# First attention of an attention-and-experts kernel: eight block preparations on ScalarE, returned rows added by GpSimd, projected rows taken ahead of row sums

## The chip, the cores and the metric

The kernel runs on one core of a Trainium2 chip. The metric is the device time of one execution in microseconds (us). The kernel before was timed in three runs: 1667.65, 1666.0 and 1662.63 us, median 1666.0 us. A profiled execution of it, a run of its own, took 1657.97 us.

## The reference

The input x has 64 sequences of 64 tokens of 256 features (4096 tokens). Two residual steps follow each other:

```python
x = x + attention1(moe1(x, cond), Wq, Wk, Wv, Wo, rel_emb)
x = x + moe2(attention2(x, ...), ...)
```

- moe1: a router picks 2 of 8 experts for every token, and two shared experts run for all tokens. The routed results of a token are added to its shared result.
- attention1: 16 heads of 16 features inside each sequence, with a bias by relative position, softmax over 64 keys, and an output projection. Its sum with x is the residual, and the mean and variance of each row are needed by the layer norm of attention2.
- attention2 (16 heads of 64, one key and value pair shared by all heads, a causal mask and an extra null key) and moe2 (8 of 64 experts) come later and are not touched by the change.

All of it is in 32-bit floats.

## The kernel before, in words

The kernel has three programs one after the other: the first experts (lines to 953), the two attentions (`attentions()`, one program of which the first attention is the first half on every engine), and the experts of the second mixture (`slot_experts()`). Each engine has a hand-written list of instructions, and semaphores order them across engines. Within an engine the order is the program's order: an instruction that waits holds everything behind it.

**Slots.** The first attention takes tiles of 128 tokens (two sequences), n = 0 to 31. Four tiles are a block (8 blocks). `slots()` calls a body for n = 0 to 34, and each engine's `slot(n)` works on several tiles at once, so that a tile passes through over four slots:

- TensorE (`tensor_program`), slot n: scores of tile n (L1082), the first "item" of the slot, transposes of the probabilities of tile n-2 (L1092), output projection of tile n-3 (L1116), the other items, attention outputs of tile n-2 (L1108). The outputs of a tile wait for `added`, which VectorE raises when it has taken the projected rows of the tile before (they share a bank).
- VectorE (`vector_program`), slot n: addition of the returned rows of one tile (L1246, L1248; slots 2 to 17), scores plus bias (L1233), row maxima (L1240) of tile n, row sums and their reciprocal of tile n-1 (L1252, L1254), its items, then the projected rows of tile n-3 (L1261) and their statistics (L1263, L1265).
- GpSimd (`gpsimd_program`), slot n: in the second and third slot of a block the keys laid apart for the next block (L243), then the shift by the maxima of tile n (L1029), then the normalization of tile n-1 (L1035), which waits for VectorE's reciprocal.
- ScalarE (`scalar_program`), slot n: exponentials of tile n-1 (L1177), its first item, transposed probabilities out of PSUM (L1182), its other items, outputs out of PSUM (L1188).
- SyncE (`sync_program`): loads of the residual rows, loads of returned rows (L1016, two tiles at a time into one of two buffers), and the fills of a later table (L1020), in order, each wait holding what is behind it.

**Items.** A block's preparation is eight items, spread over the four slots of the block before it: items 0, 1, 2 in the first slot (t = 0), 3, 4 in the second, 5, 6 in the third, 7 in the fourth. Items 0 and 1 transpose the block's rows (L207) into hT, 2 and 3 make the keys and 4 and 5 the queries (L213), 6 and 7 the values (L220). Each item is matmuls on TensorE and then a copy out of PSUM. TensorE starts item k only when item k-1 has been copied (`item_out`). ScalarE copies items 0 and 2 to 6 (L1159, L1162, L1165, L1172), VectorE items 1 (L1219) and 7 (L1227). In the last block (slots 28 to 31) twelve items of the second attention take their place, and VectorE copies every second one of these (L2012, L2016, L2020); the change leaves these with the engines that have them.

**Returned rows.** The routed results of moe1 for the second half of the tokens (16 tiles) come back from memory here, two rows for a token. They are added to `acc` before the block's item 0 reads it.

The order on VectorE, the only lines that are needed beside the printed functions:

```python
if 0 <= n - RETURNED_FROM < NT // 2:
    add_rows(n - RETURNED_FROM)
if live(n):
    add_bias(n); maxima(n)
if live(n - 1):
    row_sums(n - 1)
for k in items:
    item(k)
if live(n - 3):
    projected(n - 3)
```

Of the kernel before, what the change touches and what calls it, by code (L numbers as in the profile page):

```python
# [114 lines left out]
def build(nc, x, xT, condT, cond, bias2, mask, w1gate, w1up, w1down, wtT, wgT,  # L115
# [3 lines left out]
    with ctx:  # L119
# [836 lines left out]
        def attention1(ph, flat, later):  # L956
# [38 lines left out]
            def live(n):  # L995
                return 0 <= n < NT

            RETURNED_FROM = 2
            FILLS = [0, 6, 6, 6, 6, 6, 5, 5]

            def sync_program(sp):
                xv = x.rearrange("(t p) d -> p t d", p=P)
                assert sum(FILLS) == NBLK // 8
                filled = 0
                for b in range(NB):
                    if b >= 2:
                        sp.wait_ge(added, (b - 1) * TPB)
                    sp.dma_start(xres[:, b % 2], xv[:, b * TPB:(b + 1) * TPB, :]).then_inc(res_in[b % 2], 16)
                    if b == 0:
                        for w in range(YR):  # L1010
                            sp.wait_ge(y1_out[w], returned(w, NG1))
                    if b < 4:
                        for w in range(2):
                            sp.wait_ge(added1, 4 + 2 * max(0, 4 * b + 2 * w - 2))
                            own = slice(b * TPB + 2 * w, b * TPB + 2 * w + 2)
                            sp.dma_start(got[:, w], y1_tiles[1][:, own]).then_inc(got1_in[w], 16)  # L1016
                    if b == 0:
                        later.load(sp)
                    for g in range(filled, filled + FILLS[b]):
                        sp.dma_start(slots8[g], pad_row.unsqueeze(1).to_broadcast([P, 8, ROW])).then_inc(padded, 16)  # L1020
                    filled += FILLS[b]
                sp.wait_ge(padded, (NBLK + EB) // 8 * 16)
                sp.wait_ge(o_ps, NT)

            def gpsimd_program(pool):
                def shift(n):
                    q = sc[:, n % TPB]
                    pool.wait_ge(s_max, n + 1)
                    pool.tensor_tensor(q, q, mx[:, n % TPB].unsqueeze(2).to_broadcast([P, H1, S]),  # L1029
                                       ALU.subtract).then_inc(s_sh, 1)  # L1030

                def normalize(n):
                    q = sc[:, n % TPB]
                    pool.wait_ge(r_ready, n + 1)
                    pool.tensor_tensor(q, q, rs[:, n % TPB].unsqueeze(2).to_broadcast([P, H1, S]),  # L1035
                                       ALU.mult).then_inc(p_ready, 1)

                for w in range(YR):
                    pool.wait_ge(y1_out[w], returned(w, NG1))
                pool.memset(wide[:, 4096:8192], 0.0).then_inc(v_zero, 1)  # L1040
                later.pool_constants(pool)

                def slot(n, items):
                    b, t = n // TPB, n % TPB
                    if t in (1, 2) and b + 1 < NB:
                        keys_apart(pool, b + 1, t - 1)
                    if live(n):
                        shift(n)
                    if live(n - 1):
                        normalize(n - 1)  # L1050
                    if n == TPB:
                        later.causal_bias(pool)
                slots(slot)

            def tensor_program(pe):
                def item(k):

                    b, i = k // ITEMS, k % ITEMS
                    pe.wait_ge(item_out, k)
                    bank = item_bank(k)  # L1060
                    if k >= LATER:
                        later.item_pe(pe, k - LATER, ps[:, 1, :]).then_inc(item_ps, 1)
                    elif i < 2:
                        if b >= NB // 2:
                            pe.wait_ge(added1, b + 1 if b < 4 else 4 + 2 * (b - 3) * TPB)
                        rows_item(pe, b, i, bank)
                    elif i < 6:
                        keys_queries_item(pe, i, bank)
                    else:
                        values_item(pe, i - 6, bank)  # L1070
# [76 lines left out]
            def scalar_program(act):  # L1147
                def item(k):
                    b, i = k // ITEMS, k % ITEMS
                    if k >= LATER:  # L1150
                        if later.on_act(k - LATER):
                            act.wait_ge(item_ps, k + 1)
                            later.item_act(act, k - LATER, ps[:, 1, :]).then_inc(item_out, 1)
                        return
                    if i in (1, 7):
                        return
                    act.wait_ge(item_ps, k + 1)
                    if i == 0:
                        act.copy(hT[:, 0, :], item_bank(k)).then_inc(item_out, 1)  # L1159
                    elif i < 4:  # L1160
                        wait(act, kpd_ready, (b - 1) * C + i - 1)
                        act.copy(kT[:, i - 2, :], item_bank(k)).then_inc(item_out, 1)  # L1162
                    elif i < 6:
                        wait(act, s_ps, (b - 1) * TPB)
                        act.activation(qT[:, b % 2, i - 4, :], item_bank(k), ACT.Copy, scale=DK1 ** -0.5  # L1165
                                       ).then_inc(item_out, 1)
                    else:
                        if b == 0:
                            act.wait_ge(v_zero, 1)
                        wait(act, o_ps, (b - 1) * TPB)  # L1170
                        for dst, src in value_parts(b, 0):
                            last = act.copy(dst, src)  # L1172
                        last.then_inc(item_out, 1)

# [13 lines left out]
                    act.copy(oT[:, n % 2].rearrange("p c q -> p (c q)"), ps[:, 0, 0:C * P]).then_inc(oT_sb, 1)  # L1188

                item(6)  # L1190

                def slot(n, items):
                    if n == KNOWN + 3:
                        act.wait_ge(dev_eps, 1)
                        act.activation(dev[:, 0:KNOWN], dev[:, 0:KNOWN], ACT.Sqrt).then_inc(dev_rooted, 1)
                    if n == 2 * TPB:
                        later.act_constants(act)
                    if live(n - 1):
                        exponential(n - 1)
                    for k in items[:1]:  # L1200
                        item(k)
                    if live(n - 2):
                        transposed_p(n - 2)
                    for k in items[1:]:
                        item(k)
                    if live(n - 2):
                        output(n - 2)
# [2 lines left out]
            def vector_program(dve):  # L1210
                def item(k):
                    b, i = k // ITEMS, k % ITEMS
                    if k >= LATER:
                        if not later.on_act(k - LATER):
                            dve.wait_ge(item_ps, k + 1)
                            later.item_dve(dve, k - LATER, ps[:, 1, :]).then_inc(item_out, 1)
                    elif i == 1:
                        dve.wait_ge(item_ps, k + 1)
                        dve.tensor_copy(hT[:, 1, :], item_bank(k)).then_inc(item_out, 1)  # L1219
                    elif i == 7:  # L1220
                        dve.wait_ge(item_ps, k + 1)
                        if b == 0:
                            dve.wait_ge(v_zero, 1)
                            dve.wait_ge(item_out, k)
                        wait(dve, o_ps, (b - 1) * TPB)
                        for dst, src in value_parts(b, 1):
                            last = dve.tensor_copy(dst, src)  # L1227
                        last.then_inc(item_out, 1)

                def add_bias(n):  # L1230
                    dve.wait_ge(s_ps, n + 1)
# [6 lines left out]
                def maxima(n):  # L1238
                    dve.wait_ge(s_add, n + 1)
                    dve.tensor_reduce(mx[:, n % TPB], sc[:, n % TPB], AX.X, ALU.max).then_inc(s_max, 1)  # L1240

                def add_rows(j):
                    w, t = j // 2 % 2, j % 2
                    a_ = acc[:, 4 * TPB + j, :]
                    dve.wait_ge(got1_in[w], (2 * K1 + 1 + j // 4) * 16)
                    dve.tensor_tensor(a_, a_, got[:, w, t, 0, :], ALU.add).then_inc(added1, 1)  # L1246
                    dve.wait_ge(added1, 4 + 2 * j + 1)
                    dve.tensor_tensor(a_, a_, got[:, w, t, 1, :], ALU.add).then_inc(added1, 1)  # L1248

                def row_sums(n):  # L1250
                    dve.wait_ge(e_ready, n + 1)
# [13 lines left out]
                    dve.bn_aggr(mv1[:, n, :], bst[:]).then_inc(tile_done, 1)  # L1265
                    dve.wait_ge(tile_done, n + 1)

                item(7)
                later.dve_constants(dve)

                def slot(n, items):
# [8 lines left out]
                        dve.wait_ge(dev_known, 1)  # L1280
                    if n == KNOWN + 5:
                        later.normalized(dve, 0)
                    if 0 <= n - RETURNED_FROM < NT // 2:
                        add_rows(n - RETURNED_FROM)
                    if live(n):
                        if n == 0:
                            dve.wait_ge(bias1_in, 32)
                        add_bias(n)
                        maxima(n)
                    if live(n - 1):  # L1290
                        row_sums(n - 1)
                    for k in items:
                        item(k)
                    if live(n - 3):
                        projected(n - 3)
                slots(slot)
                dve.tensor_scalar(dev[:, KNOWN:NT], mv1[:, KNOWN:NT, 1], EPS, None, ALU.add).then_inc(dev_eps, 1)
            return sync_program, gpsimd_program, tensor_program, scalar_program, vector_program
# [1363 lines left out]
```

## Time and profile before

| | |
|---|---|
| median of three runs | 1666.0 us (1662.63 to 1667.65) |
| profiled execution | 1657.97 us, span of the trace 1656.2 us |
| busy share of the span | PE 83%, DVE 69%, POOL 59%, ACT 46% |
| first attention, scores of tile 0 to last projected row | about 270 to 551 us of the span |
| granted TensorE clock, mean | 0.939 of full |

Engine names in the profile: PE is TensorE, PEld its weight loads, DVE VectorE, ACT ScalarE, POOL GpSimd, SP SyncE. Times in a timeline count from the start of the span. A number in square brackets behind a row of a timeline is the idle time of that engine just before, with what ended it. The change touches only the stretch from 270 to 551 us, so the views below are of that stretch.

### The profile page before, as it was taken

The page shows a single profiled execution, that of the slowest core. Times are in us where ns is not written, and L with a number is a line of the kernel's source. Part 1 is how long each engine was busy: PE and PEld are TensorE (multiplying, and loading weights), DVE is VectorE, ACT ScalarE, POOL GpSimd, SP SyncE. Part 2 cuts the span into 40 slices and gives each one's busy share as a digit, 9 for nine tenths or more (in the row PEclk, how much of TensorE's full clock was granted, in tenths as well). Part 3 has the DMA queues.
Part 4 walks back from the last instruction along what each step waited for, and adds up shares of the span by engine and source line. Part 5 has one row for each costly group of instructions (what it writes and reads, how often), then busy time and mean ns, then how long its engine had stood idle before and what let it go on. Part 6 is the DMA issues. An engine that isn't in the chain of part 4 may idle for free. (4 is left out here: it accounts for less than half of the span.)

```text
span 1656.2 us, 35193 instructions
## 1 busy us (share of the span) xinstructions
PE 1381.5 (83%) x11884; PEld 1106.6 (67%) x11885; DVE 1142.8 (69%) x2699; ACT 760.5 (46%) x1346; POOL 982.8 (59%) x922
## 2 busy tenths in 40 slices
PE   6978985778887799999999999882099999999991
PEld 3768982555564576777777777651089988888891
DVE  6675783899675547879788787975045456777775
ACT  3334541444453345756667565452045544444450
POOL 4577775665663111275564756577457777777774
PEclk9999997898999899999999999987599999999996
DMA  9987562599963000021111211167766779999975
GB/s 277 288 266 237 174 211 71 153 267 260 287 186 98 27 1 2 20 79 50 61 69 43 81 52 69 55 215 248 189 193 193 211 244 298 299 304 299 299 225 191
DMA packets 193523, 281.23 MB, mean 170 GB/s; under 512 B 28515, under 2 KB 160240, under 8 KB 190582
## 3 DMA queue, kind: packets, MB, share of 16 engines
q1 hardware_dynamic: 145446, 155.12, 34.2%
q0 software_dynamic: 34560, 84.30, 14.2%
q10 hardware_dynamic: 13392, 40.11, 6.8%
q8 instruction: 82, 1.34, 0.4%
q14 instruction: 43, 0.35, 0.1%
HBM read 137.66 MB, written 152.25 MB: 175 GB/s over the span
## 5 line engine op out<-in xcount | busy, mean ns | idle before, releaser
L2395 POOL DMA_INDIRECT y_rows<-se_ys,se_yidx x320 | 325.0, 1016 | 129.5 <-issue 95.1
L1555 POOL DMA_INDIRECT x_slots<-wide,a_sidx x256 | 258.2, 1009 | 76.4 <-issue 71.3
L1542 POOL TENSOR_TENSOR flat<-flat,a_rs 128x512 f32<-128x512 f32 x64 | 69.9, 1092 | 232.5 <-DVE a_rs L2039 232.1
L2455 PE MATMUL ps<-w_up,se_xsT 128*128 x1280 | 158.4, 277 | 1.9 <-issue 1.3
L2436 PE MATMUL ps<-ident,se_xs 128*128 128x128 f32 x640 | 86.1, 279 | 87.3 <-DMA se_xs<-x_slots 86.1
L2455 PEld LDWEIGHTS ps<-w_up,se_xsT 128*128 128x128 f32 x1280 | 150.5, 193 | 4.7 <-issue 4.6
L2424 PE MATMUL ps<-wide,se_hT 128*128 x640 | 151.5, 380 | 0.8 <-ACT se_hT L2475 0.8
L2436 PEld LDWEIGHTS ps<-ident,se_xs 128*128 128x128 f32 x640 | 75.5, 144 | 100.3 <-issue 91.5
L2424 PEld LDWEIGHTS ps<-wide,se_hT 128*128 128x128 f32 x640 | 115.5, 190 | 13.4 <-issue 1.0
L1625 PE MATMUL ps<-w_up,flat 128*128 128x256 f32 x512 | 118.4, 385 | 5.4 <-ACT flat L1804 5.3
L1029 POOL TENSOR_TENSOR flat<-flat,a_mx 128x1024 f32<-128x1024 f32 x32 | 60.8, 1901 | 100.9 <-DVE a_mx L1240 100.9
L2472 ACT COPY se_xsT<-ps 128x512 f32<-128x512 f32 x80 | 46.9, 586 | 152.3 <-PE ps L2436 144.7
L1625 PEld LDWEIGHTS ps<-w_up,flat 128*128 128x128 f32 x512 | 97.5, 193 | 26.5 <-issue 7.3
L1665 PE MATMUL ps<-w_up 128*128 128x256 f32 x448 | 107.2, 387 | 3.7 <-ACT flat L1868 3.7
L2541 DVE SCALAR_TENSOR_TENSOR se_h<-ps,se_h 128x512 f32<-128x512 f32 x80 | 55.3, 691 | 64.1 <-ACT se_h L2479 63.5
L491 POOL DMA_INDIRECT y_rows<-wide,e_tail_i x80 | 79.7, 996 | 27.2 <-issue 23.0
L1665 PEld LDWEIGHTS ps<-w_up 128*128 128x128 f32 x448 | 82.2, 190 | 19.1 <-ACT flat L1868 5.1
L2479 ACT ACTIVATE se_h<-ps 128x512 f32<-128x512 f32 x80 | 47.8, 597 | 93.6 <-PE ps L2455 93.6
L2550 DVE TENSOR_SCALAR se_ys<-ps,se_tail 128x256 f32<-128x256 f32 x160 | 70.0, 479 | 29.4 <-PE ps L2424 29.4
L2038 DVE TENSOR_REDUCE a_rs<-flat 128x8 f32<-128x520 f32 x64 | 44.4, 694 | 52.3 <-ACT flat L1793 49.0
L2485 ACT ACTIVATE se_ys<-ps,se_tail 128x256 f32<-128x256 f32 x160 | 67.1, 470 | 25.6 <-PE ps L2424 25.6
L213 PE MATMUL ps<-wide 128*128 128x512 f32 x128 | 65.3, 637 | 12.3 <-DVE wide L1219 8.7
(373 smaller groups left out, 3535.2 us busy)
## 6 DMA issues: line engine op xcount, KB each, us to landing
x_slots<-wide SPq DMA_DIRECT2D x50, 1032.0 KB, 14.4
se_xs<-x_slots SPq DMA_DIRECT2D x80, 516.0 KB
se_got<-y_rows ACTq DMA_DIRECT2D x56, 512.0 KB
wide<-x_slots SPq DMA_DIRECT2D x20, 516.0 KB, 4.8
e_xr<-in_x SPq DMA_DIRECT2D x16, 512.0 KB, 6.0
w_up<-in_up SPq DMA_DIRECT2D x8, 1024.0 KB, 17.9
wide<-in_down SPq DMA_DIRECT2D x5, 1024.0 KB, 10.6
y_rows<-se_ys,se_yidx POOLq DMA_INDIRECT x320
```

What stands on the lines that cost most here:

```text
L213: last = pe.matmul(bank, w[:, c, m * P:(m + 1) * P], hT[:, c, :], start=(c == 0), stop=(c == C - 1))
L491: pool.indirect_dma_start(out=y1_rows[g // GPB], out_offset=bass.IndirectOffsetOnAxis(ap=tail_i[:, g % TR1, b:b + 1], axis=0), in_=ys[g % ...
L1542: pool.tensor_tensor(pn[:, m % 2].rearrange("p j h k -> p h j k"), sc[:, m % 2, :, :, 0:S], rs[:, m % 2].rearrange("p (h j) -> p h j", h=2 ...
L1555: pool.indirect_dma_start(out=x_slots, out_offset=bass.IndirectOffsetOnAxis(ap=sidx[:, r % 2, t, k_:k_ + 1], axis=0), in_=stage[:, t, k_, ...
L1625: last = pe.matmul(ps[:, 7, 0:D], oT[:, j, :], wo[:, j, :], start=(j == 0), stop=(j == J2 - 1))
L1665: last = pe.matmul(bank[:, a * 2 * P:(a + 1) * 2 * P], wq[:, c, (2 * jj + a) * P:(2 * jj + a + 1) * P], xT_[:, c, u * 2 * P:(u + 1) * 2 * ...
L2395: pool.indirect_dma_start(out=y_rows, out_offset=bass.IndirectOffsetOnAxis(ap=yidx[:, (w - 2) % TR, b:b + 1], axis=0), in_=ys[:, (w - 2) % ...
L2424: last = pe.matmul(y_bank(w, side)[:, (b % 2) * D:(b % 2 + 1) * D], hT[:, b, :], w_dn[:, bass.ds(e[b], 1), :].rearrange("p o n -> p (o n)" ...
L2436: last = pe.transpose(ps[:, b // 2, (b % 2 * C + c) * P:(b % 2 * C + c + 1) * P], xs[:, w % XR, b, c * P:(c + 1) * P], ident[:])
L2455: last = pe.matmul(z_bank[:, b * P:(b + 1) * P], xsT[:, (w - 1) % 2, b, c, :], w_up[:, bass.ds(e[b], 1), c, :].rearrange("p o m -> p (o m) ...
L2485: last = act.activation(ys[:, (w - 2) % TR, b, :], y_bank(w, 0)[:, b * D:(b + 1) * D], ACT.Copy, scale=tail[:, (w - 2) % TR, b, 1:2])
L2550: last = dve.tensor_scalar(ys[:, (w - 2) % TR, b, :], y_bank(w, 1)[:, (b - 2) * D:(b - 1) * D], tail[:, (w - 2) % TR, b, 1:2], None, ALU.mult)
```

## The change

ScalarE copies items 1 and 7 too, so that it makes all eight copies of a block; in the fourth slot of a block, whose only item is item 7, it takes the transposed probabilities first. GpSimd adds the returned rows, two tiles in two instructions of 128x512, at the start of slots 3, 4, 7, 8, 11, 12, 15 and 16. VectorE has neither any more, and takes the projected rows of tile n-3 right behind the maxima, ahead of the row sums. The waits on `added1` of SyncE and TensorE are rewritten for the new count.

```diff
-            RETURNED_FROM = 2
+            RETURNED_AT = {4 * (i // 2) + 3 + i % 2: i for i in range(NT // 4)}
...
-                            sp.wait_ge(added1, 4 + 2 * max(0, 4 * b + 2 * w - 2))
+                            sp.wait_ge(added1, 4 + 2 * max(0, 2 * b + w - 1))
...
+                def add_rows(i):
+                    a_ = acc[:, NT // 2 + 2 * i:NT // 2 + 2 * i + 2, :]
+                    pool.wait_ge(got1_in[i % 2], (2 * K1 + 1 + i // 2) * 16)
+                    pool.tensor_tensor(a_, a_, got[:, i % 2, :, 0, :], ALU.add).then_inc(added1, 1)
+                    pool.wait_ge(added1, 4 + 2 * i + 1)
+                    pool.tensor_tensor(a_, a_, got[:, i % 2, :, 1, :], ALU.add).then_inc(added1, 1)
...
                 def slot(n, items):
                     b, t = n // TPB, n % TPB
+                    if n in RETURNED_AT:
+                        add_rows(RETURNED_AT[n])
                     if t in (1, 2) and b + 1 < NB:
                         keys_apart(pool, b + 1, t - 1)
...
-                            pe.wait_ge(added1, b + 1 if b < 4 else 4 + 2 * (b - 3) * TPB)
+                            pe.wait_ge(added1, 4 + 2 * (b - 3) * K1)
...
-                    if i in (1, 7):
-                        return
                     act.wait_ge(item_ps, k + 1)
-                    if i == 0:
-                        act.copy(hT[:, 0, :], item_bank(k)).then_inc(item_out, 1)
+                    if i < 2:
+                        act.copy(hT[:, i, :], item_bank(k)).then_inc(item_out, 1)
...
-                        for dst, src in value_parts(b, 0):
+                        for dst, src in value_parts(b, i - 6):
...
                 item(6)
+                item(7)
 
                 def slot(n, items):
+                    early = [k for k in items[:1] if k % ITEMS != 7]
...
-                    for k in items[:1]:
+                    for k in early:
                         item(k)
                     if live(n - 2):
                         transposed_p(n - 2)
-                    for k in items[1:]:
+                    for k in items[len(early):]:
                         item(k)
...
-                    if 0 <= n - RETURNED_FROM < NT // 2:
-                        add_rows(n - RETURNED_FROM)
                     if live(n):
                         if n == 0:
                             dve.wait_ge(bias1_in, 32)
                         add_bias(n)
                         maxima(n)
+                    if live(n - 3):
+                        projected(n - 3)
                     if live(n - 1):
                         row_sums(n - 1)
                     for k in items:
                         item(k)
-                    if live(n - 3):
-                        projected(n - 3)
```

Left out of the diff: VectorE's `add_rows` and its branches for items 1 and 7, which are deleted.

## Rows read from the trace of the kernel before

**Rows 1.** Windows of two blocks of slots: busy us by engine, clock, DMA share.
```profile
319.84:351.18 31.34, 25.75 (x350) 18.21 (x344) 29.34 (x42) 15.37 (x27) 19.87 (x12) 0.95 0.93 254
477.58:506.15 28.57, 24.14 (x352) 16.75 (x345) 21.41 (x34) 13.79 (x22) 18.81 (x10) 1.00 0.61 172
```

**Rows 2.** Groups by line, 270 to 520 us: busy us, mean ns of one.
```profile
L1246 DVE TENSOR_TENSOR acc<-acc,w_up 128x256 f32<-128x256 f32 x16 | 17.2, 1076 | 0.5
...
L1227 DVE COPY wide<-ps 64x256 f32<-64x256 f32 x32 | 13.1, 408 | 23.0 <-ACT wide L1172 22.7
L1172 ACT COPY wide<-ps 64x256 f32<-64x256 f32 x32 | 11.7, 366 | 26.8 <-POOL wide L1040 16.3 <-PE ps L220 10.3
...
L1159 ACT COPY wide<-ps 128x512 f32<-128x512 f32 x7 | 4.1, 581 | 5.4 <-PE ps L207 5.4
```

**Rows 3.** Waits, 305 to 560 us: total us, times, longest.
```profile
PE ps L1108 <- DVE acc L1261: 28.1, 14, 4.2
```

**Rows 4.** Timeline, end of slot 11 and start of slot 12.
```profile
373.58 0.84 PE L1108 MATMUL ps<-flat,wide 128*32 128x64 f32 x32 [3.79 <-DVE acc L1261]
...
374.35 1.16 PE L1082 MATMUL ps<-wide 32*64 32x128 f32 x32
```

**Rows 5.** Timeline, slot 9 (second of its block): start us, duration us.
```profile
351.18 0.69 PE L1082 MATMUL ps<-wide 32*64 32x128 f32 x32
...
353.24 1.22 DVE L1240 TENSOR_REDUCE a_mx<-flat 128x16 f32<-128x1024 f32 x1
353.63 1.04 PE L1092 MATMUL ps<-ident,flat 128*128 128x128 f32 x8
...
354.38 1.21 DVE L1252 TENSOR_REDUCE a_rs<-flat 128x16 f32<-128x1024 f32 x1
...
354.50 1.03 PE L1116 MATMUL ps<-wide 128*128 128x256 f32 x4
...
355.79 0.36 DVE L1261 TENSOR_TENSOR acc<-ps,flat 128x256 f32<-128x256 f32 x1
...
356.87 1.72 DVE L1246 TENSOR_TENSOR acc<-acc,w_up 128x256 f32<-128x256 f32 x1
...
357.76 0.69 PE L1082 MATMUL ps<-wide 32*64 32x128 f32 x32
```

**Rows 6.** Timeline, slots 19 and 20, fourth and first of their blocks.
```profile
428.84 0.69 PE L1082 MATMUL ps<-wide 32*64 32x128 f32 x32
...
435.78 0.65 PE L1108 MATMUL ps<-flat,wide 128*32 128x64 f32 x32 [2.13 <-DVE acc L1261]
...
436.36 0.69 PE L1082 MATMUL ps<-wide 32*64 32x128 f32 x32
...
441.71 3.36 PE L213 MATMUL ps<-wide 128*128 128x512 f32 x4 [1.89 <-DVE wide L1219]
```

**Rows 7.** The page's costliest groups: GpSimd on 128x512, in the second attention.
```profile
L1542 POOL TENSOR_TENSOR flat<-flat,a_rs 128x512 f32<-128x512 f32 x64 | 69.9, 1092 | 232.5 <-DVE a_rs L2039 232.1
```

**Rows 8.** DMA issues, 262 to 560 us: KB each, median us to landing.
```profile
w_up<-y_rows SPq DMA_DIRECT2D x8, 512.0 KB, 5.8
```

**Rows 9.** Timeline, the drain behind slot 31.
```profile
542.93 0.25 DVE L1254 RECIPROCAL a_rs<-a_rs 128x16 f32<-128x16 f32 x1
...
543.26 1.90 POOL L1035 TENSOR_TENSOR flat<-flat,a_rs 128x1024 f32<-128x1024 f32 x1 [7.76 <-DVE a_rs L1254]
...
545.22 1.09 PE L1092 MATMUL ps<-ident,flat 128*128 128x128 f32 x8 [0.96 <-POOL flat L1035]
...
546.15 1.03 PE L1116 MATMUL ps<-wide 128*128 128x256 f32 x4
...
547.28 0.42 DVE L1261 TENSOR_TENSOR acc<-ps,flat 128x256 f32<-128x256 f32 x1 [3.14 <-PE ps L1116]
```

**Rows 10.** Timeline, the start of slot 28 and an item copy of slot 29.
```profile
498.27 0.69 PE L1082 MATMUL ps<-wide 32*64 32x128 f32 x32
...
510.82 1.67 DVE L2016 COPY a_v<-ps 64x256 f32<-64x256 f32 x4
```

More of the change, by code:

```diff
@@ L1216, in item @@
                             later.item_dve(dve, k - LATER, ps[:, 1, :]).then_inc(item_out, 1)
[L1217 to L1228, printed above, removed]
                 def add_bias(n):
@@ L1240, in maxima @@
                     dve.tensor_reduce(mx[:, n % TPB], sc[:, n % TPB], AX.X, ALU.max).then_inc(s_max, 1)
[L1242 to L1248, printed above, removed]
                 def row_sums(n):
@@ L1266, in projected @@
                     dve.wait_ge(tile_done, n + 1)
-                item(7)
                 later.dve_constants(dve)
```

## The prediction

> **What bounds it now.** I read the granted clock and busy shares first, then the stretch of the first attention by blocks, then the waits there, then the timeline slot by slot. While returned rows are added, VectorE is busy 29.3 of a block's 31.3 us; afterwards 21.4 of 28.6, and TensorE is the fuller engine [rows 1]. One addition takes 1.08 us on average, though it reads only 256 elements [rows 2], and 1.72 us where a GpSimd instruction lies beside it [rows 5]. What TensorE waits for is VectorE's projected rows: 28.1 us in 14 waits [rows 3]. The longest ones end the fourth slot of a block, where VectorE copies item 7 (four copies of 0.41 us) ahead of the projected rows. After such a pause of 3.79 us the scores take 1.16 instead of 0.69 us: the clock has fallen to its lower level [rows 4]. So a block now has two fully packed slots (the second lasts 6.58 us, 351.18 to 357.76) [rows 5] and two with holes: the fourth 7.52 us even without additions, and the first, where the keys wait 1.89 us for VectorE's copy of item 1 [rows 6].
>
> **The parts and their prices.** Two returned tiles cost GpSimd two instructions of 128x512, 1.09 us each by its nearest row, another operation on that shape and engine [rows 7]: 2.2 us with the wait between them. Bounds: 1.5 us, if only the longer stream counts, and 3.8 us, the price of two full 128x1024 instructions [rows 9]; I take 2.2, the same shape. The Trainium skill (GPSIMD Engine Reference, section Performance versus the Vector engine) puts such an addition at about twice VectorE's time. By that, with VectorE's 0.42 us for 256 elements [rows 9], it would be some 3.4 us for the two, inside the bounds. GpSimd is busy 19 us of a block [rows 1]; with two pairs that is 23.4, under the 28 us that I find below, and at 3.8 us a pair 26.6, still under it. ScalarE is busy 14 to 15 us of a block and gets 0.58 for item 1 and 4 times 0.37 for item 7 [rows 2]. Behind these wait outputs and exponentials that have over a microsecond of slack. SyncE's loads of returned rows now wait for GpSimd's additions, but are issued about a block ahead of use, and land after 5.8 us [rows 8]: cost nothing, unless that lead goes. What is queued behind a late load is the shift and the normalization.
>
> **The new order on VectorE has a price.** Offsets from a slot's scores on TensorE, by slot 9 [rows 5]: maxima start at 2.06, and the next instruction 1.14 later, at 3.20. Row sums and reciprocal take 1.41, projected rows with statistics 1.08. The projected rows can start 1.13 after their matmul starts [rows 9]. In slot 9 that matmul starts at 3.32, so they start at 4.45, the row sums at 5.53, and the reciprocal at 6.77 (1.24 later). GpSimd's normalization follows a reciprocal's start by 0.33 and lasts 1.90 [rows 9], so it ends at about 9.0 instead of 7.2. In the second and third slot the next transposes (6.58 plus 2.45) are just late enough to hide that.
>
> In the fourth slot item 7 starts 1.08 after the scores (it waits for item 6's copies), so transposes are at 2.91, projection at 3.78, projected rows at 4.91, outputs 0.5 later at 5.42, and the next slot begins at 6.00 instead of 7.5. But the normalization ends at 9.43, which is 3.43 into the first slot of the next block; the transposes there are needed at 1.2. TensorE pauses 2.27 us. Then: transposes 3.49, projection 4.36, item 1 5.22 to 5.82, ScalarE's copy to 6.5, keys 6.56, outputs 8.37, end 8.95. Without the pause that would be 6.7.
>
> A block is therefore 6.58 + 6.61 + 6.00 + 8.95 = 28.14 us. Moving projected rows forward buys nothing where items have left VectorE: behind the row sums (3.20 + 1.41 = 4.61) they would be in time in the fourth slot too.
>
> **The sum,** against the profiled execution (1657.97 us, span 1656.2, 1.8 around it; 8.0 below the median of the runs shown, from which I count off the difference).
> - Slots 0 to 4: item copies 0.7 us earlier, the first late transposes 1.2 later: +0.5.
> - Slots 5 to 27, 319.84 to 498.27 [rows 1, 10]: 178.4 us now; five blocks of 28.14 and three slots of 19.2 make 159.9: -18.5. About 8 of these are slow-clock stretches that this figure assumes away.
> - Slots 28 to the end: here VectorE still copies every second item, and row sums and items both move behind the projected rows. In slot 28 transposes pause as above and the item 1 copy starts at 8.0 instead of 4.7; the slot is 11.2 instead of 7.9: +3.3. In slot 29 the copy that starts 4.67 after its scores [rows 1, 10] starts at 7.58; the end, which no longer waits for projected rows behind the last item, moves by +1.6. Slot 30 by the same reckoning +0.8. In slots 31 to 34 the last row sums go behind a projected tile and the last transposes, now at 545.22 [rows 9], move by +2.5. Together +8.2.
> - The clock. Bounds: nothing, or every one of ten pauses (seven of 2.27 us in first slots, three of 2.9 to 4.3 in slots 28, 29 and 31) followed by a slow stretch of 1.6 us, by slot 20, whose pauses of 2.13 and 1.89 us were followed by keys of 3.36 us, against slot 28 with like pauses at full clock: 9.47 less 7.88. All ten: +16. The pauses of 3.79 us were always followed by one, those near 2 us once in two. I take half, five: +8.0.
>
> Sum: 0.5 - 18.5 + 8.2 + 8.0 = -1.8 us: **1664 us**. About 0.3% (5 us) is what a measurement of this kernel can tell from no change, so this is no change. The second attention starts when the last rows are added, and DMA is at a share of 0.61 in the last full block and not filling it [rows 1], so I let the difference pass through.
>
> **Rivals.**
> 1. *The clock stays up.* The pauses that certainly drop it (3.79) are gone from the middle; if none of the new ones does it: -9.8, 1656 us. For it: slot 28's pauses near 2 us left it at full rate. Against: rows 6. Chance 0.20.
> 2. *The row sums are not late in effect* (the projection's result comes earlier, or the pause overlaps what I count elsewhere): without seven pauses of 2.27 us and the slow stretches behind them, -1.8 - 15.9 - 5.6 = -23, 1643 us. Against: each step of the chain is a row. Chance 0.12.
> 3. *Slower: the pauses put TensorE at half clock every time,* in the first slot of each block and in slots 28, 29 and 31. Price +16 in place of +8: +6.2, 1672 us. It decides from the eighth slow stretch on. For it: every pause of 3.79 us did so, and slot 20's shorter ones. Against: slot 28's. Chance 0.16. The Trainium skill (TensorE: Matmul & The Clock Gate, section HAM oscillation) says that a wait of TensorE before each group of matmuls makes each group start at the half rate. By that rule this rival holds; the trace agrees for the pauses of 3.79 us [rows 4], and no run here shows yet the ones of 2.3.
> 4. *Returned rows come too late for GpSimd,* which then holds shift and normalization: eight loads, each late by part of its 5.8 us, some +10 us. Against: VectorE never waited for them before. Chance 0.05.
>
> **How the numbers follow.** The forecast, with its own range of 1660 to 1669, has the remaining 0.47. Faster by over 0.3%: rivals 1 and 2, 0.32, and a little of the forecast's edge, 0.33. Slower by over 0.3%: rivals 3 and 4, 0.21. Within: 0.46. The range leaves out rival 2 and the worst of 4, and adds some 2 us for the spread of the runs to rivals 1 and 3: 1652 to 1674.
>
> **What would show it.** Right: no TensorE wait for projected rows in the fourth slot; waits of its transposes for GpSimd's normalization of 2 us or more in each first slot; blocks of about 28 us; slots 28 to the end longer by 8 us or more; GpSimd's 128x512 additions near 1.1 us; clock falls in about half the first slots. Wrong: blocks near 26 us without those waits (rival 2), the end unmoved, or GpSimd waiting for a load.

## The result and the profile after

The kernel after took 1677.91 us in the median of 10 runs (1667.87 to 1682.76); the kernel before, timed beside it, 1663.7 us (1660.21 to 1668.41, 10 runs). The ratio is 1.0073, 95% interval 1.0052 to 1.0095: slower by about 0.7%, above the predicted 1664 us and above the range's 1674. The profiled execution of after took 1667.79 us, 9.8 more than that of before, where the medians differ by 14.2. The text below goes by these two executions.

The second attention's first matmul starts at 560.10 us instead of 550.91, 9.2 later; what follows is 0.6 longer. Of the 9.2, 0.95 us are there already at the scores of tile 0 (270.76 against 269.81), ahead of what was changed; the rest lies in the first attention. Cut at the scores of tiles 5 and 28: up to slot 5 +1.7 with these 0.95, slots 5 to 27 169.4 us instead of 178.4 (-9.0), slots 28 to the end 69.1 instead of 52.6 (+16.5). The windows of that last part, slots 28, 29, 30 and 31 to the end, of after (span, then busy us of PE, PEld, DVE, ACT, POOL, granted clock, DMA share, GB/s):

```profile
490.97:503.11 12.14, 7.43 (x95) 4.82 (x89) 6.83 (x10) 3.77 (x7) 5.71 (x3) 0.86 1.09 290
503.11:519.28 16.17, 11.17 (x108) 6.30 (x103) 6.97 (x12) 3.05 (x5) 3.80 (x2) 0.89 0.11 31
519.28:529.41 10.13, 8.56 (x96) 4.65 (x89) 5.71 (x9) 3.42 (x5) 3.81 (x2) 1.00 0.01 2
529.41:560.10 30.69, 20.78 (x186) 11.80 (x181) 10.38 (x19) 7.05 (x11) 5.71 (x3) 0.78 0.05 15
```

The same four windows of before:

```profile
498.27:506.15 7.88, 5.96 (x96) 4.06 (x89) 5.34 (x8) 3.40 (x5) 3.76 (x2) 1.00 1.09 305
506.15:518.98 12.83, 9.54 (x108) 5.91 (x102) 7.00 (x12) 3.04 (x5) 3.76 (x2) 1.00 0.36 99
518.98:528.33 9.35, 8.57 (x96) 4.65 (x89) 5.45 (x8) 3.42 (x5) 3.76 (x2) 1.00 0.01 3
528.33:550.91 22.58, 15.25 (x186) 9.35 (x181) 10.04 (x19) 7.04 (x11) 5.66 (x3) 1.00 0.06 17
```

TensorE runs nearly the same instructions in both, yet is busy 47.9 us of after's 69.1 and 39.3 of before's 52.6: 8.6 of the 16.5 us are matmuls that take longer, at a mean clock of 0.78 to 0.89 where it was 1.00. The other 7.9 are idle time. Read busy time and idle time apart in such windows: the first is the clock, the second the waits.

TensorE's waits from 305 to 560 us of after (total us, times, longest) answer to [rows 3]:

```profile
PE ps L1101 <- POOL flat L1035: 19.7, 9, 3.5
PE ps L1117 <- DVE acc L1250: 4.9, 8, 0.6
PE ps L1985 <- DVE w_up L2006: 4.8, 2, 3.3
PE ps L1985 <- DVE a_v L2002: 4.3, 1, 4.3
```

The wait for the projected rows, 28.1 us before, is nearly gone. In its place the transposes wait for GpSimd's normalization, and in the last block items wait for VectorE's copies. Slot 16, the first of its block, shows the chain (timeline of after, start and duration):

```profile
400.19 0.42 DVE L1250 TENSOR_TENSOR acc<-ps,flat 128x256 f32<-128x256 f32 x1 [1.57 <-PE ps L1125]
...
401.33 1.22 DVE L1241 TENSOR_REDUCE a_rs<-flat 128x16 f32<-128x1024 f32 x1
401.35 0.69 PE L1091 MATMUL ps<-wide 32*64 32x128 f32 x32
...
402.58 0.25 DVE L1243 RECIPROCAL a_rs<-a_rs 128x16 f32<-128x16 f32 x1
...
402.92 1.90 POOL L1035 TENSOR_TENSOR flat<-flat,a_rs 128x1024 f32<-128x1024 f32 x1 [0.71 <-DVE a_rs L1243]
...
404.88 1.09 PE L1101 MATMUL ps<-ident,flat 128*128 128x128 f32 x8 [2.25 <-POOL flat L1035]
405.80 1.03 PE L1125 MATMUL ps<-wide 128*128 128x256 f32 x4
```

The row sums start when the next slot's scores do, behind projected rows that TensorE delivered late in the slot; the normalization ends 3.5 us into the slot and TensorE has stood still for 2.25. Here the matmuls behind the pause run at their full-clock times. Slot 20, four slots on, has the same pause and the other outcome:

```profile
433.24 1.27 PE L1101 MATMUL ps<-ident,flat 128*128 128x128 f32 x8 [2.25 <-POOL flat L1035]
434.31 1.91 PE L1125 MATMUL ps<-wide 128*128 128x256 f32 x4
436.01 1.06 PE L207 MATMUL ps<-ident,acc 128*128 128x128 f32 x4
```

The projection takes 1.91 us instead of 1.03. In the last block the pauses, and what follows them, are longer (timeline of after):

```profile
512.41 3.68 PE L1985 MATMUL ps<-w_up 128*128 128x512 f32 x4 [4.32 <-DVE a_v L2002]
...
534.93 1.22 DVE L1241 TENSOR_REDUCE a_rs<-flat 128x16 f32<-128x1024 f32 x1
536.18 0.25 DVE L1243 RECIPROCAL a_rs<-a_rs 128x16 f32<-128x16 f32 x1
536.35 0.63 DVE L2006 TENSOR_SCALAR w_up<-ps 128x512 f32<-128x512 f32 x1
...
537.03 3.78 PE L1985 MATMUL ps<-w_up 128*128 128x512 f32 x4 [3.28 <-DVE w_up L2006]
541.50 3.78 PE L1985 MATMUL ps<-w_up 128*128 128x512 f32 x4 [0.69 <-ACT w_up L1994]
...
553.09 1.64 PE L1101 MATMUL ps<-ident,flat 128*128 128x128 f32 x8 [3.46 <-POOL flat L1035]
554.52 1.92 PE L1125 MATMUL ps<-wide 128*128 128x256 f32 x4
```

An item that takes 1.98 us at full clock takes 3.68 and twice 3.78. GpSimd's additions, in the groups from 305 to 560 us (busy us, mean ns), answer to [rows 2, 7]:

```profile
L1046 POOL TENSOR_TENSOR acc<-acc,w_up 128x512 f32<-128x512 f32 x7 | 8.9, 1271 | 0.0
L1048 POOL TENSOR_TENSOR acc<-acc,w_up 128x512 f32<-128x512 f32 x7 | 8.9, 1267 | 0.6
```

### The profile page after: what moved, and what is told of

It reads as the page before. It is cut to its first block and busy times, and to the rows that moved or that the text cites. A ratio compares the mean times of both kernels' runs of the same rounds, so it can differ in the third digit from the quotient of the medians.

```text
span 1666.1 us, 35191 instructions
## 1 busy us (share of the span) xinstructions
PE 1391.6 (84%) x11884; PEld 1110.4 (67%) x11885; DVE 1099.0 (66%) x2628; ACT 776.3 (47%) x1385; POOL 1002.0 (60%) x938
## 3 DMA queue, kind: packets, MB, share of 16 engines
q0 software_dynamic: 34560, 84.30, 14.2%
## 5 line engine op out<-in xcount | busy, mean ns | idle before, releaser
L2441 PEld LDWEIGHTS ps<-w_up,se_xsT 128*128 128x128 f32 x1280 | 154.0, 197 | 3.4 <-issue 3.1
L1035 POOL TENSOR_TENSOR flat<-flat,a_rs 128x1024 f32<-128x1024 f32 x32 | 62.0, 1937 | 62.5 <-DVE a_rs L1243 61.8
```

The costliest lines, as they stand in the source:

```text
L2441: last = pe.matmul(z_bank[:, b * P:(b + 1) * P], xsT[:, (w - 1) % 2, b, c, :], w_up[:, bass.ds(e[b], 1), c, :].rearrange("p o m -> p (o m) ...
```

## The experiments

Four theories are tested. **A:** the new order on VectorE is the loss, through late row sums and late item copies. **B:** GpSimd's additions, 1.27 us each, are. **C:** the copies moved to ScalarE are. **D:** the half clock behind the pauses is a good part of A's price.

**The old order in the changed kernel.** Row sums and items ahead of the projected rows:

```diff
-                    if live(n - 3):
-                        projected(n - 3)
                     if live(n - 1):
                         row_sums(n - 1)
                     for k in items:
                         item(k)
+                    if live(n - 3):
+                        projected(n - 3)
```

> The changed kernel with VectorE's order of before (row sums, items, projected rows); ScalarE's copies and GpSimd's additions stay as changed. Theory A (the row sums behind the projected rows make the normalization late, and that makes the pauses): the pauses of TensorE for the normalization in first slots go, a block of slots falls from about 30 to 26 us, slots 28 to the end return to about 53 us, and the kernel comes out some 25 to 30 us under the kernel before, near 1635 us. Rival B (GpSimd's additions ahead of the shift are what makes it late): the pauses stay and the time stays within 5 us of the changed kernel's 1678. Rival C (ScalarE's added copies hold exponentials and outputs): as B, with waits for ScalarE in the fourth slots.

1634.31 us, ratio to before 0.9871 (0.9837 to 0.9905). Of the transposes' waits for the normalization 4.3 us are left, in ten waits (280 to 520 us). TensorE's two largest waits there are:

```profile
PE ps L1117 <- DVE acc L1250: 14.1, 13, 2.5
PE ps L213 <- ACT wide L1166: 4.8, 7, 0.7
```

Slots 28 to the end take 52.6 us again. One reordering separates a gain of 1.3% from a loss of 0.7%; A holds, and B and C can't be the loss.

**Projected rows between row sums and items.** Only the row sums go back to the front:

```diff
-                    if live(n - 3):
-                        projected(n - 3)
                     if live(n - 1):
                         row_sums(n - 1)
+                    if live(n - 3):
+                        projected(n - 3)
                     for k in items:
```

> The changed kernel with the projected rows between the row sums and the items. Theory A: like the order of before in slots 5 to 27 (no items are left on VectorE there), and in slots 28 to 31, where VectorE copies every second item, the outputs no longer wait behind an item's copy but the copy starts about 1.1 us later: within 2 us of the run with the order of before, near 1635 us. Rivals B and C: within 5 us of the changed kernel.

1638.21 us, ratio 0.9875 (0.9832 to 0.9919), as the kernel above within the intervals. What had to come first are the row sums. In the blocks before the last the two kernels have the same order, as no item is left on VectorE there. In the last block the items' place does show, which the expectation had at under 2 us: TensorE's waits for VectorE's copies are 2.9, 3.0 and 2.9 us against 1.8, 1.4 and 1.8 in the kernel above, and slots 28 to the end take 56.7 us against 52.6. So of the 16.5 us that the new order costs there, the row sums' place makes about 12.4 and the items' place about 4.

**The new order alone,** in the kernel before (the same move as in the diff of the change, nothing else):

> The kernel before with one edit: projected rows ahead of the row sums and the items; VectorE keeps the additions and the copies of items 1 and 7. Theory A: slower than before, by 10 to 30 us: the late sums delay the transposes, the copies of items 1 and 7 move behind them too, and slots 28 to the end take 15 us more, as in the changed kernel. Rivals B and C (the order costs nothing by itself): within 5 us of before or faster, since the outputs of the fourth slot no longer wait behind item 7.

1689.19 us, ratio 1.0210 (1.0176 to 1.0244). TensorE's longest waits in its first attention:

```profile
PE ps L213 <- DVE wide L1219: 17.1, 6, 3.6
PE ps L207 <- DVE wide L1227: 13.8, 6, 2.4
PE ps L1108 <- DVE acc L1261: 6.7, 8, 1.1
```

This is 33 us over the before beside it (1656.4), more than the 10 to 30 expected, and in part for another reason. The late ones here are items 1 and 7, still VectorE's in this kernel, now behind projected rows and row sums; up to slot 28 no pause for the normalization of the kind above is left beside them. Slots 28 to the end take 69.9 us, as in the changed kernel. The order costs 2.1% alone, and 2.0% (1.0073 over 0.9871) with the other two parts.

**Busy pauses.** The changed kernel, with unused matmuls put where TensorE waits: ahead of the late transposes of each block and of three items of the last block. They add work; nothing waits for their result.

```diff
+                    if k - LATER in (2, 4, 10):
+                        pe.wait_ge(pT_sb, NT - 5 + (k - LATER) // 3)
+                        keep_busy({2: 4, 4: 7, 10: 5}[k - LATER])
...
+                def keep_busy(count):
+                    for i in range(count):
+                        pe.matmul(ps[:, 6, 0:256], ident[:], wo[:, 0, :], start=True, stop=True)
...
+                    if n >= 2 and n % TPB == 2 and n < NT - 2:
+                        keep_busy(5)
+                    if n == NT - 1:
+                        keep_busy(6)
```

> The changed kernel, with matmuls whose results are not used put into TensorE's pauses: five of 128x256 ahead of the transposes in the first slot of each block, four, seven and five ahead of the items 2, 4 and 10 of the last block, six ahead of the last transposes. Theory D (a good part of the loss is the clock, which falls in those pauses): the keys behind the pauses take 2.0 and not 3.4 to 3.8 us, slots 4 to the end get 12 to 16 us shorter, about 1664 us. If the pauses themselves are all of it: the time stays within 5 us of the changed kernel's 1678, or grows.

1657.55 us, ratio 1.0012 (0.9984 to 1.0041), from 1.0073. Its windows from the scores of tile 8 to those of tile 28, and from there to the end:

```profile
341.86:487.17 145.31, 133.41 (x1776) 92.47 (x1771) 104.09 (x151) 82.99 (x139) 108.80 (x61) 1.00 0.92 261
487.17:548.17 61.00, 51.85 (x519) 33.72 (x513) 29.90 (x49) 17.28 (x26) 19.01 (x10) 1.00 0.24 73
```

The same two windows of the changed kernel:

```profile
340.85:490.97 150.12, 129.09 (x1727) 87.80 (x1721) 104.09 (x151) 83.06 (x139) 108.82 (x61) 0.94 0.92 251
490.97:560.10 69.13, 47.94 (x464) 27.56 (x459) 29.89 (x49) 17.29 (x26) 19.02 (x10) 0.85 0.24 65
```

With TensorE occupied the clock stays at 1.00 in both windows; they are 4.8 and 8.1 us shorter, though the same dependences hold. D holds, and has its size: 12.9 us in one execution. Slots 4, 8, 16 and 20 take 9.10 us each, as slot 16 of the changed kernel did, where the clock had stayed up by itself. The remaining 8.4 us of the last window over before's 52.6 are the waits themselves. The profiled execution as a whole is no shorter (1668.43 us), as what comes behind the first attention took 1118.5 us in it and 1106.0 in that of the changed kernel; the median of 12 runs and the two windows show the gain.

**The copies alone,** in the kernel before: ScalarE's items 1 and 7 as in the change, VectorE's order and additions as before.

> The kernel before with ScalarE's part alone: it copies items 1 and 7; additions stay on VectorE, and its order is that of before. Theory A: a gain in both halves (VectorE loses 2.3 us a block, and item 7 no longer stands ahead of the projected rows): 15 to 25 us under the kernel before; with additions VectorE still bounds a block at 28 us or more, without them a block takes 26 us. Rival C (ScalarE's added copies hold what is behind them): no gain, or slower.

1646.76 us, ratio 0.9931 (0.9905 to 0.9958). TensorE still waits 28.0 us for projected rows, but in 20 waits of at most 2.5 us where [rows 3] had 14 of up to 4.2. C is refuted: this part is a gain. It is 10.5 us under the before beside it (1657.23), less than the 15 to 25 expected: the additions stay on VectorE, and the blocks of slots 8 and 12 take 30.8 and 32.4 us where they took 31.5 and 32.4. The gain lies in the later ones (those of slots 16, 20 and 24: 28.3, 28.2 and 27.8 instead of 29.7, 32.7 and 29.2).

**The additions alone,** in the kernel before: GpSimd's two instructions for two tiles as in the change, nothing else.

> The kernel before with GpSimd's part alone: it adds the returned rows; VectorE keeps the copies of items 1 and 7 and its order. Theory A: blocks with additions fall from about 32 us to the 29 to 30 us that the blocks without them take, the rest stays: 6 to 12 us under the kernel before. Rival B (the additions hold the shift and the normalization): no gain, or slower, with waits of TensorE for the normalization.

1649.91 us, ratio 0.9957 (0.9923 to 0.9991). B is refuted too: 7.3 us under the before beside it, as expected, though the interval ends close to 1. 1.27 us each on an engine with room is better than 1.08 us on the fullest one.

**The old order in the last block only.**

```diff
-                    if live(n - 3):
+                    if live(n - 3) and n < NT - TPB:
                         projected(n - 3)
...
                         item(k)
+                    if live(n - 3) and not (n < NT - TPB):
+                        projected(n - 3)
```

> The changed kernel with VectorE's order of before from slot 28 on. Theory A says the end of the stage lost 16 us by the new order, through VectorE's item copies behind the row sums: 12 to 16 us under the changed kernel, so within 5 us of the kernel before. If the middle's pauses were the loss: under 5 us less than the changed kernel.

1652.38 us, ratio 0.9968 (0.9934 to 1.0003). Slots 28 to the end take 54.0 us, against 69.1; in the blocks before, the transposes go on waiting for the normalization:

```profile
PE ps L1101 <- POOL flat L1035: 17.6, 9, 3.3
```

**The new order in the last block only** (the same conditions the other way round).

> The other half: the order of before up to slot 27, the changed order from slot 28 on. Theory A: blocks of 26 us in the middle, and the long end of the changed kernel, 64 to 69 us: 10 to 16 us more than the run with the order of before throughout (1634), about 0.5% under the kernel before. If the middle's pauses were the loss: like that run, 1634.

1644.89 us, ratio 0.9922 (0.9888 to 0.9957). Its windows of slots 28 to the end:

```profile
473.61:482.62 9.01, 6.12 (x95) 4.04 (x88) 5.43 (x8) 3.77 (x7) 4.98 (x3) 1.00 1.10 323
482.62:498.74 16.12, 11.11 (x110) 6.39 (x103) 6.97 (x12) 3.05 (x5) 3.80 (x2) 0.89 0.24 70
498.74:508.86 10.12, 8.55 (x94) 4.64 (x89) 5.71 (x9) 3.42 (x5) 3.80 (x2) 1.00 0.01 2
508.86:539.56 30.70, 20.79 (x188) 11.79 (x182) 10.38 (x19) 7.04 (x11) 5.70 (x3) 0.78 0.04 14
```

From slot 29 on these are the windows of the changed kernel to 0.05 us, clock and all. Both places cost: against the full old order (0.9871) the new one costs about 0.5% in the last block alone and about 1.0% in the earlier blocks alone. How the loss divides is not settled by these ratios, whose intervals are 0.3 to 0.4% to either side: giving the last block its old order back gains 1.0% (1.0073 to 0.9968). By the windows the last block's share is 13.3 to 15.1 us, 0.8 to 0.9% (66.0 us here against 52.6, and 69.1 against 54.0).

**The changed kernel again, the old order again, and one more step.** The last kernel is the one with row sums first, and ScalarE also makes the six copies of the last block that VectorE had:

```diff
-                return i in (0, 2) or i >= 4 and i % 2 == 0
+                return True
...
-                if i == 0:
-                    return act.activation(xT_[:, 0, :], src, ACT.Copy, scale=gin[:, 0:1])
+                if i < C:
+                    return act.activation(xT_[:, i, :], src, ACT.Copy, scale=gin[:, i:i + 1])
...
+                if i == 3:
...
+                            last = act.copy(
```

> The changed kernel once more, beside the two kernels below on one chip. Theory A (the order on VectorE costs about 1.9 per cent and the two other parts give back about 1.3): ratio to the kernel before 1.004 to 1.010; rivals of it have no other number here, the run sizes the distance to the next two.

> The changed kernel with row sums and items ahead of the projected rows once more: 0.984 to 0.991 by theory A; if the first measurement was one chip's, nearer to 1.00.

> As the run above, and ScalarE also makes the six copies of the last block that VectorE had. Theory A': what is left over in slots 28 to 31 are waits of TensorE for VectorE's item copies (1.8, 1.4 and 0.7 to 1.2 us in the trace of the first such kernel), so the end gets 3 to 8 us shorter: ratio to the kernel before 0.980 to 0.986, stage end minus slot 28 from 52.6 to 45 to 50 us. Rival: two engines on the copies hide each other, and ScalarE, which also has exponentials, probabilities and outputs there, becomes late: no gain or 2 to 6 us longer, with waits of TensorE for ScalarE in place of those for VectorE.

Beside a before of 1659.97 us: the changed kernel 1669.63, ratio 1.0054 (1.0027 to 1.0082); row sums first 1637.24, 0.9846 (0.9800 to 0.9892); with all copies on ScalarE 1629.88, 0.9823 (0.9785 to 0.9860). The first two repeat. Windows of slots 28 to the end of the third:

```profile
471.37:478.27 6.90, 6.12 (x95) 4.04 (x88) 4.71 (x7) 4.46 (x8) 4.66 (x3) 1.00 1.09 305
478.27:488.28 10.01, 9.32 (x110) 5.88 (x103) 4.86 (x7) 5.00 (x10) 4.04 (x3) 1.00 0.70 194
488.28:497.53 9.25, 8.56 (x95) 4.65 (x89) 4.71 (x7) 4.14 (x7) 3.76 (x2) 1.00 0.01 2
497.53:517.58 20.05, 14.92 (x187) 9.41 (x181) 8.76 (x17) 8.24 (x13) 5.66 (x3) 1.00 0.06 20
```

46.2 us instead of 52.6, as the expectation had it: ScalarE has room there, and no item waits for VectorE any more. The ratios' intervals overlap, so the gain of this step in the whole time is shown by these windows and not by the median. It is the fastest of the versions tried, about 30 us under the kernel before.

## Why the prediction missed

**The step that failed is the clock's: "I take half, five: +8.0".** That the pauses would come, and that some would drop the clock, was forecast; how many, and for how long, was not. Of the ten pauses that the sum counts, eight came with the lower clock: those of the first slots 4, 8, 12, 20, 24 and 28, and of slots 29 and 31. Slot 16's and the second of slot 28 (2.46 us) left it up. Slot 16 took 9.09 us to the next scores; slots 4, 8, 12, 20 and 24 took 10.77, 10.42, 11.54, 10.54 and 10.37 (in slot 24 it was down at the first item already, 1.04 us instead of 0.66, behind a pause of 1.47). Less slot 16's 9.09, and less 1.07 for slot 12's longer pause, that is 1.7 us in slot 4 and 5.4 in the other four. Slots 28 to the end add 8.6 of longer matmuls. Together 15.7 us, twice the term; from slot 8 on it is 14.0, of which filling the pauses gave back 12.9. So the price sits at the upper bound of +16, not at its middle.

The error has two halves. The share of pauses that drop the clock was taken from two cases of before, slots 20 and 28, which is no frequency: three more stretches are some 4.8 us by the sum's own 1.6. And 1.6 us for each, about right for the first slots (1.3 to 1.7) and for slots 28 and 29 (1.5 and 1.6), was too little for slot 31, where two items in a row took 3.78 us instead of 1.98 (4.1 us with what follows them). A pause of 3.46 us ahead of the last transposes, which is not among the ten, added 1.4.

**Rival 3 is nearly what happened:** eight slow stretches, the number from which it decides, at 15.7 us where it has 16. It had 0.16, by the same two cases, and the time came out at +9.8 instead of its +6.2 through the small terms below. The Trainium skill (TensorE: Matmul & The Clock Gate, section HAM oscillation) describes a kernel in which a DMA wait ahead of each group of matmuls makes each group start at the lower rate. The trace agrees in slot 20 (projection 1.91 us against 1.03) and not in slot 16, with the same pause of 2.25 us; the waits that the section describes are longer than these.

**The walk through a block held.** Slots of 6.58, 6.61 and 6.00 us were 6.58, 6.69 and 6.00; the pause of 2.27 us was 2.25 in slots 4, 8, 16, 20 and 28; the first slot of 8.95 us was 9.09 where the clock stayed up. The middle gave -9.0 and not -18.5: 5.4 of the difference is the clock, 1.1 slot 12, where the normalization took 2.98 us while VectorE made constants of the second attention, and the other 3.0 are small ones: 0.9 and 1.0 in slots 23 and 26 (6.86 and 7.63 us), and a tenth of a microsecond in each first and third slot.

**The last block's waits held too.** Idle time grew by 7.9 us, +8.2 was predicted. Less the longer matmuls, slots 28 to 31 lost 2.8, 1.7, 0.8 and 2.6 us; predicted were 3.3, 1.6, 0.8 and 2.5.

**Additions:** 1.27 us each, 2.54 a pair, not 2.2: inside the bounds, hidden as said. The Trainium skill's ratio (GPSIMD Engine Reference, section Performance versus the Vector engine) had given an estimate of some 3.4 for the pair; the trace lies between it and the row that was taken. The nearest row was another operation in place on the same shape; here a second operand comes from another tile with a stride; whether that makes the difference was not tried. **Copies on ScalarE** cost nothing that shows, and are a gain of 0.7% alone. **Rival 4** didn't occur: ahead of its additions GpSimd stood still for 0.6 us in 14 instructions. **"Moving projected rows forward buys nothing"** was right and understated: taking it back is worth 2%, as the first two experiments show; most of that is the place of the row sums.

**The sum put right:** clock +15.7 instead of +8.0 (+7.7), slot 12 +1.1, small differences of the middle +3.0, the head without slot 4's clock 0.0 instead of +0.5 (-0.5), the last waits -0.3, behind the stage +0.6. That is 11.6 over the forecast of -1.8, and the two executions differ by +9.8. The range ended at 1674 because only 2 us were added to rival 3 for all unknowns; the median of one set of runs lay 4 us above it, that of the other (1669.63) inside.

**What stays open** is why slot 16's pause left the clock up and slot 20's didn't; both show 2.25 us in the trace. It isn't the slot: in the second trace of the same kernel slot 16 fell (projection 1.91 us) and slots 8 and 28 stayed up (1.03), again with pauses of 2.24 and 2.25 us. Over both traces and that of the old order in the last block, the clock fell behind 11 of 15 such pauses. The second trace has seven of the ten pauses slow, so half was too few there too. Nor was it tried which of the fillers matter.

## What to carry to other kernels

When two operations on an in-order engine can be swapped, follow both results to the engine that waits longest: here one freed a bank within the slot, and the other began a chain of 3.5 us over VectorE and GpSimd that crossed into the next one. Price a new pause of TensorE as the pause plus the slowdown of everything that runs until the clock is back, and lean to the bound, not the middle, where only a few cases are seen (here eight and seven of ten pauses, in two traces). A change of three parts that comes out slower can hold two good ones: time each alone before dropping it.

## What the hardware showed unexpectedly

- Unused matmuls in the pauses held the granted clock at 1.00 (0.94 and 0.85 without) and made the kernel some 10 us faster, though they are pure extra work.
- A GpSimd addition of 128x512 took 1.27 us where another operation of that shape took 1.09, and a normalization that mostly takes 1.90 us took 2.98 while VectorE worked on a 2x2048 tile (slot 12).
- The same kernel's runs differ by more than 1%: the changed one 1659.09 to 1679.2 us in one set of 12, with the mean granted clock from 0.939 down to 0.924. Some of it lies outside the stage that was changed: from the second attention's first matmul to the end, which no version touches, the 13 traces take 1103 to 1119 us. A stage is better compared by its own windows.
